# Attention and mixture-of-experts layer on one core: transfers reordered at the front, the up product moved behind the next body's first experts chunk, body 1's scores moved ahead of its second norm

## The chip, the cores and the metric

The kernel runs on one core of one Trainium2 chip. The metric is the device time in microseconds (us) of one execution. The core's engines are TensorE (PE, with its weight loads shown apart as PEld), VectorE (DVE), ScalarE (ACT), GpSimd (POOL) and SyncE (SP, which here only issues transfers).

## The reference, cut to what matters

The input holds 16 sequences of 256 tokens with 256 features, all float32.

```python
x = x + xattn(layernorm(x), ctx, query_mask, key_mask)   # rope, 16 heads on 4 key heads of 16, softmax
h0 = layernorm(x)
# the feed-forward part, for every sequence:
xc  = silu(einsum('bdl,ed->bel', causal_conv3(h0), pw_w) + pw_b)
x1  = h0 + xc
rw  = top-2 softmax weights over 8 experts of (x1 @ router_w.T + router_b)
ye  = silu(einsum('bsd,eod->bseo', x1, expert_w) + expert_b)     # all 8 experts
moe = sum_e rw * ye @ out_w.T + out_b
h   = norm_w * rmsnorm(x1 + moe)
x   = x + h + (gelu(h @ ff_down_w.T + ff_down_b) @ ff_up_w.T + ff_up_b)
```

## The kernel before

The work is a software pipeline over the sequences, written by hand: every engine has its own program, and semaphores tie them together. Nothing reorders it; the order of each engine's work is the order of its code. `pipeline` calls `body(b)` for b = -1, 0, 1, 2, 3, then loops over 4 to 13 two at a time, then calls 14, 15 and 16, and `drain` ends the work. In `body(b)` four sequences are in flight: `Fr` (sequence b+1: keys, values, the q product and rope; its operands are split into three bf16 terms and sent by small transfers to the stacks `q_stack` and `k_stack`), `A` (sequence b: `scores` in eight chunks, `maxima` of each on DVE, the transposed maxima back into the stack by a transfer, `scores_T`, exponentials, `values`), `M1` (sequence b-1: the attention's output product, the second norm, the convolution, the pointwise product, the router), `M2` (sequence b-2: eight expert chunks `experts`, their weighted sum `combine`, the output product, the rms norm, and the gelu branch), and `M3` (sequence b-3: the last addition and the store).

Body -1 also holds the front: SP issues the input and weight transfers one after another in one queue (L295 to L327), DVE builds the mask rows (`mask_rows`), POOL fills constant tiles (`later_consts`). The float32 weights are held in `w_late`, a view on the end of the scratch tile `work`; ACT writes their rounded part to `w_hi`, and DVE the remainder to `w_lo`, in two pieces: up to MIDDLE (2,064 columns), and the experts' (4,096 columns). Products run three times, on high and low parts (`mm3`, L1140 to L1142).

Names that the steps touch: `xn` is a normed input, `xT_hi` and `xT_lo` its transposed parts; `o_sb` the attention's output in two halves, written by DVE (`o0_ready`) and ACT (`o1_ready`, L578 `work<-g`); L1348 transposes it to `sc`; `on` is that output divided by its sums, `onT_hi` and `onT_lo` its transposed parts (transposes L1151 `g<-ident,work`); `hT_hi` and `hT_lo` also serve the experts' sum; `gl`, `gl_hi`, `gl_lo` are the gelu and its parts. PSUM holds `sc` (two tiles), `e_bank` (`e`) and `g_bank` (`g`). The product "down" ends a body on PE, ACT's gelu and POOL's `gl_lo` follow it, and "up" stands in the next body ahead of its first scores, in `e_bank[1]`; the second experts chunk, which reuses that bank, waits for the addition `add_up` on DVE.

## Time and profile before

| what | value |
|---|---|
| runs | 785.74, 780.27, 785.66 us; median 785.66 us |
| profiled execution | 776.34 us, its span 774.5 us |
| busy share of the span | PE 87%, PEld 60%, DVE 69%, ACT 59%, POOL 34% |
| mean granted TensorE clock | 0.957 of full speed |

The span runs from the first to the last instruction of the profiled execution. Busy time of PE counts pipelined products and is not PE at its peak. The page gives sums over the whole span; where an edit acts is read from the timeline (instructions in order of time) and from the waits.

### The profile page before, as it was taken

The numbers are of one execution on the slowest core, as the hardware profiler recorded it, in microseconds if no ns is written. First come the engines' busy times: TensorE is split into PE (matmuls) and PEld (weight loads), VectorE is DVE, ScalarE is ACT, GpSimd is POOL, SyncE is SP. The second block draws the span as 40 slices with busy tenths as digits, with TensorE's granted clock in tenths as the row PEclk, the third lists the DMA queues.
The fourth block names the chain that finished last, engine by engine and source line by source line (L and its number), as shares of the span: only waits on it lengthen the run. The fifth ranks groups of instructions, "written<-read, shape, count | busy, mean of one in ns | idle before, by whom it ended". The sixth has DMA issues, their size and how long they took to land.

```text
span 774.5 us, 13914 instructions
## 1 busy us (share of the span) xinstructions
PE 677.0 (87%) x4232; PEld 467.8 (60%) x4232; DVE 537.6 (69%) x1129; ACT 456.1 (59%) x728; POOL 265.1 (34%) x441
## 2 busy tenths in 40 slices
PE   3367689999999999999999999999989998888895
PEld 3324456665757666675757666675757665565674
DVE  6394669686876859686877869686877868483553
ACT  1334355757565665657575665657575666657543
POOL 4452141524234251524234251524243252313132
PEclk9558599999999999999999999999999999999996
DMA  4741213131221213131221213131322203000000
GB/s 134 192 94 37 50 38 57 36 70 38 55 55 38 39 50 52 37 69 36 55 52 38 39 48 52 47 59 36 57 49 39 40 23 48 23 16 1 14 15 14
DMA packets 48946, 37.63 MB, mean 49 GB/s; under 512 B 7856, under 2 KB 40016, under 8 KB 48784
## 3 DMA queue, kind: packets, MB, share of 16 engines
q1 hardware_dynamic: 47552, 36.56, 21.9%
q10 hardware_dynamic: 1360, 0.66, 0.4%
q8 instruction: 17, 0.28, 0.2%
q14 instruction: 17, 0.14, 0.1%
HBM read 16.98 MB, written 4.21 MB: 27 GB/s over the span
## 4 chain that ended last, share of the span: by engine, by line
PE 29%; issue 23%; DVE 20%; POOL 11%; ACT 6%; DMA 4%; SPq 1%; DVEq 1%; POOLq 1%; ACTq 0%
DVE mx L842 8%; DMA q_stack<-mT 4%; PE e L1140 4%; DVE work L858 3%; PE sc L1192 3%; PE e L1142 3%; PE e L1141 3%; DVE work L999 3%; ACT work L574 3%; PE g L1207 3%; POOL hot L517 2%; POOL work L526 2%; PE sc L1175 2%; PE g L1140 2%; PE e L1145 2%
## 5 line engine op out<-in xcount | busy, mean ns | idle before, releaser
L842 DVE TENSOR_REDUCE mx<-sc 128x4 f32<-128x1024 f32 x128 | 151.9, 1219 | 14.0 <-PE sc L1175 13.8
L574 ACT ACTIVATE work<-sc 128x1024 f32<-128x1024 f32 x128 | 123.7, 1021 | 8.0 <-PE sc L1192 7.3
L567 ACT ACTIVATE work<-e 128x512 f32<-128x512 f32 x120 | 71.1, 593 | 78.5 <-PE e L1145 77.6
L1140 PE MATMUL e<-w_hi,u_hi 128*128 128x512 f32 x240 | 103.9, 433 | 0.0
L1142 PE MATMUL e<-w_hi,u_lo 128*128 128x512 f32 x240 | 95.2, 397 | 0.0
L1141 PE MATMUL e<-w_lo,u_hi 128*128 128x512 f32 x240 | 94.2, 393 | 0.0
L1192 PE MATMUL sc<-q_stack,k_stack 99*128 99x512 bf16 x256 | 71.0, 389 | 21.2 <-DMA q_stack<-mT 10.6
L858 DVE SCALAR_TENSOR_TENSOR work<-work,rw 128x256 f32<-128x256 f32 x210 | 87.0, 479 | 3.6 <-ACT work L567 3.5
L1175 PE MATMUL sc<-k_stack,q_stack 97*128 97x256 bf16 x512 | 77.1, 286 | 8.9 <-DVE mx L842 8.2
L1207 PE MATMUL g<-work,v_aug 128*32 128x512 f32 x512 | 68.9, 610 | 3.2 <-ACT work L574 3.1
L1175 PEld LDWEIGHTS sc<-k_stack,q_stack 97*128 97x128 bf16 x512 | 49.7, 101 | 27.3 <-DVE mx L842 16.4
L1145 PE MATMUL e<-bias_rows,ones_b 128*128 128x512 bf16 (+1 forms) x180 | 63.8, 355 | 0.0
L473 POOL TENSOR_TENSOR cv_lo<-work,cv_hi 128x512 fp32r<-128x512 f32 x16 | 20.4, 1278 | 125.6 <-ACT cv_hi L578 125.6
L1192 PEld LDWEIGHTS sc<-q_stack,k_stack 99*128 99x128 bf16 x256 | 19.7, 98 | 68.3 <-ACT work L574 39.4
L1142 PEld LDWEIGHTS e<-w_hi,u_lo 128*128 128x128 f32 x240 | 45.1, 188 | 10.6
L483 POOL TENSOR_TENSOR work<-z,work 128x512 f32<-128x512 f32 x16 | 18.9, 1180 | 92.5 <-DVE work L1023 92.5
L1140 PEld LDWEIGHTS e<-w_hi,u_hi 128*128 128x128 f32 x240 | 45.4, 189 | 6.2
L1141 PEld LDWEIGHTS e<-w_lo,u_hi 128*128 128x128 f32 x240 | 45.5, 190 | 5.7
L834 DVE TENSOR_TENSOR hT_lo<-e,hT_hi 128x512 fp32r<-128x512 f32 x30 | 20.7, 691 | 37.4 <-ACT hT_hi L578 37.4
L578 ACT ACTIVATE onT_hi<-g 128x512 fp32r<-128x512 f32 x16 | 9.6, 597 | 54.3 <-PE g L1151 54.3
L1045 DVE SCALAR_TENSOR_TENSOR work<-e,rstd,norm_w 128x256 f32<-128x256 f32 x30 | 13.2, 480 | 38.5 <-POOL rstd L496 38.5
L1145 PEld LDWEIGHTS e<-bias_rows,ones_b 128*128 128x128 bf16 x180 | 17.3, 96 | 33.9 <-issue 32.6
(228 smaller groups left out, 1667.4 us busy)
## 6 DMA issues: line engine op xcount, KB each, us to landing
q_stack<-qk_t SPq DMA_DIRECT2D x186, 64.0 KB
xin<-in_x_tok SPq DMA_DIRECT2D x16, 256.0 KB, 3.1
ctxin<-in_ctx_T SPq DMA_DIRECT2D x16, 256.0 KB, 3.2
xres<-in_x_tok SPq DMA_DIRECT2D x16, 256.0 KB, 3.9
out_y<-work SPq DMA_DIRECT2D x15, 256.0 KB, 2.0
k_stack<-qk_t SPq DMA_DIRECT2D x96, 32.0 KB
work<-in_w_experts SPq DMA_DIRECT2D x1, 2048.0 KB, 9.3
rope_q<-in_rope_q SPq DMA_DIRECT2D x1, 512.0 KB, 3.8
```

The costliest lines, as they stand in the source:

```text
L567: s.activation(ys[:, e % 4].rearrange("p a d -> p (a d)"), e_bank[e % 2], ACT.Silu).then_inc(S["ys_ready"], 1)
L574: s.activation(probs[:, r % 2, 2 * (c % 2):2 * (c % 2) + 2].rearrange("p g n -> p (g n)"), sc[c % 2], ACT.Exp).then_inc(S["exp_ready"], 1)
L842: v.tensor_reduce(mx[:, q, R * g:R * g + R], sc[(c + 1) % 2].rearrange("p (r n) -> p r n", r=R), axis=AX.X, op=ALU.max).then_inc(S["max_re ...
L858: v.scalar_tensor_tensor(acc[:, q], src, weight, acc[:, q], ALU.mult, ALU.add).then_inc(S["comb_step"], 1)
L999: v.scalar_tensor_tensor(cv[:, k], z[:, k, tap:T + tap], conv_w[:, k, tap:tap + 1], cv[:, k], ALU.mult, ALU.add).then_inc(S["conv_step"], 1)
L1140: t.matmul(dst, l_hi, r_hi, start=start, stop=False)
L1141: t.matmul(dst, l_hi, r_lo, start=False, stop=False)
L1142: return t.matmul(dst, l_lo, r_hi, start=False, stop=stop)
L1145: return t.matmul(dst, ones_b, bias_rows[:, at:at + n], start=False, stop=stop)
L1175: last = t.matmul(sc[(c + 1) % 2][:, r * T:(r + 1) * T], q_stack[0:S_ROWS, p, R * g + r, q * P:(q + 1) * P], k_stack[0:S_ROWS, p, g], star ...
L1192: last = t.matmul(sc[c % 2][:, i * 512:(i + 1) * 512], k_stack[0:ST_ROWS, p, g, kt * P:(kt + 1) * P], q_stack[0:ST_ROWS, p, R * g + 2 * ha ...
L1207: last = t.matmul(g_bank[half][32 * g:32 * g + 32], v_aug[:, p, kt, g], probs[:, r % 2, g], start=(kt == 0), stop=(kt == NT - 1))
```

## The change

The change has three parts.

Front. SP issues the second sequence's input and context right behind the rope tables; the write of the mask rows goes behind the small loads; the experts' weights leave the front and are issued in body 0, behind a new wait until the first sequence's stacks have landed, as are body 0's input loads; the transfers of `bias_rows` (`bias_stack`) go to the end of SP's body 0. For the first stack the mask rows go first, and ACT issues six of the transfers (two from term 0 and four from term 1; before four from term 1 and two from term 2), SP the others. DVE norms the first input ahead of `mask_rows`; `late_biases` goes behind the second input's statistics. POOL fills the `k_stack` rows early and the other tiles once the first input is normed, and scales the second input (`ln1_scale(1)`) ahead of its term 2. ACT rounds the experts' weights at the end of body 0, and DVE computes their remainder in body 1 behind `mx_t`.

Up product. "down", gelu and `gl_lo` go from a body's end to the next body: on PE down stands behind the output transposes, ahead of the q product; up goes behind the first scores and the first experts chunk, and from `e_bank[1]` to `g_bank[1]`, so that it waits for the rope of q, and the attention's output product waits for `add_up`. DVE's first maximum goes ahead of `add_up`.

Body 1. Its score chunk 2 goes ahead of the attention's output product, and 5 and 6 ahead of the transposes of the second norm; the maxima follow.

```diff
@@ SP, front
             sp.dma_start(rope_k, a["rope_k"]).then_inc(S["rope_in"], 16)
-            sp.wait_ge(S["mask_ready"], 2)
-            sp.dma_start(key_dram, key_row).then_inc(S["mask_rows_out"], 16)
-            sp.dma_start(alive_dram, alive_row).then_inc(S["mask_rows_out"], 16)
+            load(1, 1)
...
-            sp.dma_start(w_late_k("experts"), a["w_experts"]).then_inc(S["wx_in"], 16)
...
+            sp.wait_ge(S["mask_ready"], 2)
+            sp.dma_start(key_dram, key_row).then_inc(S["mask_rows_out"], 16)
+            sp.dma_start(alive_dram, alive_row).then_inc(S["mask_rows_out"], 16)
@@ SP, body
-                if live(b + 2):
+                if isinstance(b, int) and b == 0:
+                    sp.wait_ge(S["q_stack_in"], 16 * Q_DMAS)
+                    sp.wait_ge(S["k_stack_in"], 16 * K_DMAS)
+                if live(b + 2) and not (isinstance(b, int) and b == -1):
                     load(b + 2, p)
+                if isinstance(b, int) and b == 0:
+                    sp.dma_start(w_late_k("experts"), a["w_experts"]).then_inc(S["wx_in"], 16)
...
-                if isinstance(b, int) and b == -1:
+                if isinstance(b, int) and b == 0:
                     bias_stack()
@@ POOL
+            def gelu_lo(m):
+                wait(pool, "gl_hi_ready", m + 1)
+                wait(pool, "up_mm", m)
+                g.tensor_tensor(gl_lo, gl, gl_hi.bitcast(F32), ALU.subtract).then_inc(S["gl_lo_ready"], 1)
...
+                if M3:
+                    gelu_lo(m3)
                 if isinstance(b, int) and b == -1:
                     ln1_scale(0)
-                    pool.wait_ge(S["ln1_rstd"], 1)
+                    pool.wait_ge(S["xn_ready"], 2)
                     later_consts()
...
+                    if isinstance(b, int) and b == -1:
+                        ln1_scale(1)
                     wait(pool, "t1_ready", n + 1)
@@ ACT
+                if M3:
+                    gelu(m3)
...
                 if A:
                     wait(act, "pv_mm", 4 * b + 4)
                     wait(act, "oT_mm", 2 * b)
                     copy(o_sb[:, 1], g_bank[1], "o1_ready")
-                if M2:
-                    act.preload_act_table(ACT.Gelu)
-                    wait(act, "dn_mm", m2 + 1)
...
+                if isinstance(b, int) and b == 0:
+                    act.wait_ge(S["wx_in"], 16)
+                    copy(w_hi[:, MIDDLE:], w_late[:, MIDDLE - EARLY:], "wx_hi_ready")
@@ DVE
                     alive()
+                    ln1_apply(0, 0)
                     mask_rows()
-                    ln1_apply(0, 0)
...
+                second = isinstance(b, int) and b == 1
+                if A:
+                    maxima(b, 0)
                 if M3:
                     add_up(m3)
-                if A:
-                    maxima(b, 0)
+                if A and not second:
                     maxima(b, 1)
...
+                if second:
+                    maxima(b, 1)
+                    maxima(b, 2)
@@ PE
+            def down(m):
+                wait(pe, "hT_lo_ready", m + 1)
+                for k in range(NK):
+                    last = mm3(e_bank[1][:, 0:T], w_k(w_hi, "down")[:, k], w_k(w_lo, "down")[:, k], hT_hi[:, k],
+                               hT_lo[:, k], k == 0, k == NK - 1)
+                last.then_inc(S["dn_mm"], 1)
...
+                if M3:
+                    down(m3)
                 if Fr:
                     wait(pe, "xT_lo_ready", n + 1)
...
+                if A:
+                    scores(b, p, 0)
+                if M2:
+                    experts(b, p, 0)
                 if M3:
+                    if Fr:
+                        wait(pe, "rope_q_step", 3 * n + 3)
                     up(m3)
-                if A:
-                    scores(b, p, 0)
-                if M2:
-                    experts(b, p, 0)
```

The order of SP's queue before, from the experts' weights to the first stack (`k_stack<-qk_t` and `q_stack<-qk_t` are the stack's transfers):

```order
L322 DMA work<-in_w_experts 128x4096
L323 DMA conv_w<-in_conv_w 128x6
L324 DMA conv_b<-in_conv_b 128x2
L325 DMA pw_b<-in_b_pw 128x2
L326 DMA down_b<-in_b_down 64x1
L327 DMA norm_w<-in_norm_w 128x256
L291 DMA xin<-in_x_tok 128x512
L293 DMA ctxin<-in_ctx_T 128x512
L356 DMA k_stack<-qk_t 16x4x256 x3
L361 DMA q_stack<-qk_t 8x16x256 x6
L365 DMA q_stack<-alive_rows 1x16x256
L366 DMA k_stack<-key_rows 1x4x256
```

And now, from the mask rows' write to the experts' weights:

```order
L327 DMA key_rows<-key_row 16x256
L328 DMA alive_rows<-alive_row 16x256
L360 DMA q_stack<-alive_rows 1x16x256
L362 DMA k_stack<-key_rows 1x4x256
L368 DMA k_stack<-qk_t 16x4x256 x3
L373 DMA q_stack<-qk_t 8x16x256 x4
L368 DMA k_stack<-qk_t 16x4x256 x2
L386 DMA k_stack<-qk_t 16x4x256
L391 DMA q_stack<-qk_t 8x16x256 x2
L292 DMA xin<-in_x_tok 128x512
L294 DMA ctxin<-in_ctx_T 128x512
L351 DMA work<-in_w_experts 128x4096
```

The mask rows' write and the experts' weights have changed sides of the first stack, and the second sequence's loads (`xin`, `ctxin` ahead of the stack before) are gone from here; those behind the stack now are the third sequence's.

DVE in body 1 before, from its first maxima (`mx<-sc`) to the silu (the last row; the ones ahead are the second norm's statistics and the convolution):

```order
L842 TENSOR_REDUCE mx<-sc 128x4 x2
L834 TENSOR_TENSOR onT_lo<-g,onT_hi 128x512
L967 TENSOR_TENSOR x<-g,xres 128x512
L972 BN_STATS st<-x 128x6 x2
L978 BN_AGGR mv<-st 128x2 x2
L981 TENSOR_SCALAR ve<-mv 128x2
L842 TENSOR_REDUCE mx<-sc 128x4 x3
L999 SCALAR_TENSOR_TENSOR work<-z,conv_w,work 128x256 x4
L842 TENSOR_REDUCE mx<-sc 128x4 x3
L1008 TENSOR_SCALAR mx_t<-mx 128x2x16
L1009 SCALAR_TENSOR_TENSOR mx_t<-mx,mx_t 128x2x16
L1023 SCALAR_TENSOR_TENSOR work<-g,pw_b,work 128x256 x4
```

And now, from behind the first maximum to the experts' remainder `w_lo`:

```order
L860 TENSOR_TENSOR onT_lo<-g,onT_hi 128x512
L868 TENSOR_REDUCE mx<-sc 128x4 x2
L995 TENSOR_TENSOR x<-g,xres 128x512
L1000 BN_STATS st<-x 128x6 x2
L1006 BN_AGGR mv<-st 128x2 x2
L1009 TENSOR_SCALAR ve<-mv 128x2
L868 TENSOR_REDUCE mx<-sc 128x4 x4
L1030 SCALAR_TENSOR_TENSOR work<-z,conv_w,work 128x256 x4
L868 TENSOR_REDUCE mx<-sc 128x4
L1040 TENSOR_SCALAR mx_t<-mx 128x2x16
L1041 SCALAR_TENSOR_TENSOR mx_t<-mx,mx_t 128x2x16
L1045 TENSOR_TENSOR w_lo<-work,w_hi 128x4096
```

Two maxima now stand between `onT_lo` and the addition to `x`, four between the statistics and the convolution, one behind it, and the remainder stands ahead of the silu.

PE at the border between two bodies before (body 2 to body 3; `e<-hT_hi,w_hi` and its like are down, `e<-wv,ctxin` the values of the next sequence, `sc<-ident,work` the output transposes):

```order
L1151 MATMUL g<-ident,xn 128x128 x4
L1140 MATMUL e<-hT_hi,w_hi 128x256
L1141 MATMUL e<-hT_lo,w_hi 128x256
L1142 MATMUL e<-hT_hi,w_lo 128x256
L1140 MATMUL e<-hT_hi,w_hi 128x256
L1141 MATMUL e<-hT_lo,w_hi 128x256
L1142 MATMUL e<-hT_hi,w_lo 128x256
L1339 MATMUL e<-wv,ctxin 128x64 x4
L1348 MATMUL sc<-ident,work 128x128 x8
```

And now:

```order
L1186 MATMUL g<-ident,xn 128x128 x4
L1384 MATMUL e<-wv,ctxin 128x64 x4
L1393 MATMUL sc<-ident,work 128x128 x8
L1175 MATMUL e<-hT_hi,w_hi 128x256
L1176 MATMUL e<-hT_lo,w_hi 128x256
L1177 MATMUL e<-hT_hi,w_lo 128x256
L1175 MATMUL e<-hT_hi,w_hi 128x256
L1176 MATMUL e<-hT_lo,w_hi 128x256
L1177 MATMUL e<-hT_hi,w_lo 128x256
```

Down has moved behind the output transposes. The up product, eight rows in all, has moved in the same way past the first scores (one group of four) and the first experts chunk (seven rows).

## Rows read from the trace of the kernel before

**Rows 1.** SP's queue up to 32 us (timeline): start us, us, engine, line
```profile
5.36 0.54 SPq L305 DMA_DIRECT2D rope_k<-in_rope_k  x1
...
11.81 0.35 SPq L308 DMA_DIRECT2D key_rows<-key_row  x1
...
17.59 0.59 SPq L322 DMA_DIRECT2D work<-in_w_experts  x1
...
21.80 0.36 SPq L291 DMA_DIRECT2D xin<-in_x_tok  x1
...
31.68 0.63 SPq L374 DMA_DIRECT2D k_stack<-qk_t  x1
```

**Rows 2.** Other engines up to 30 us (timeline; idle time before, its end in brackets)
```profile
6.89 1.97 DVE L892 TENSOR_SCALAR work<-work 16x256 f32<-16x256 f32 x1
...
11.71 0.71 DVE L879 TENSOR_SCALAR xn<-xin,mv,rstd 128x256 f32<-128x256 f32 x2
...
22.02 0.84 ACT L578 ACTIVATE qk_t<-qk 128x768 bf16<-128x768 f32 x1 [7.73 <-POOL qk L455]
...
29.73 0.75 DVE L866 BATCH_NORM_STATS2 st<-xin 128x6 f32<-128x256 f32 x2 [7.27 <-DMA xin<-in_x_tok]
```

**Rows 3.** Body 0's score maxima and second scores (timeline)
```profile
40.12 9.40 DVE L842 TENSOR_REDUCE mx<-sc 128x4 f32<-128x1024 f32 x8
...
54.13 1.89 PE L1192 MATMUL sc<-q_stack,k_stack 99*128 99x512 bf16 x4 [1.91 <-DMA q_stack<-mT]
```

**Rows 4.** Body 1, from its start to the silu (timeline)
```profile
67.33 1.06 PE L1348 MATMUL sc<-ident,work 128*128 128x128 f32 x8 [0.38 <-issue]
...
70.87 0.60 ACT L578 ACTIVATE onT_hi<-g 128x512 fp32r<-128x512 f32 x1 [3.64 <-PE g L1151]
...
77.44 0.69 DVE L967 TENSOR_TENSOR x<-g,xres 128x512 f32<-128x512 f32 x1 [3.20 <-PE g L1142]
...
84.49 1.67 DVE L999 SCALAR_TENSOR_TENSOR work<-z,conv_w,work 128x256 f32<-128x256 f32 x4 [1.48 <-ACT work L708]
...
86.90 1.26 POOL L473 TENSOR_TENSOR cv_lo<-work,cv_hi 128x512 fp32r<-128x512 f32 x1 [5.91 <-ACT cv_hi L578]
...
89.91 0.19 DVE L1009 SCALAR_TENSOR_TENSOR mx_t<-mx,mx_t 128x32 bf16<-128x32 f32 x1
...
94.30 1.66 DVE L1023 SCALAR_TENSOR_TENSOR work<-g,pw_b,work 128x256 f32<-128x256 f32 x4 [4.20 <-ACT work L733]
```

**Rows 5.** The weights' two splits, and POOL beside the second (timeline)
```profile
34.93 5.42 ACT L578 ACTIVATE w_hi<-work 128x2064 fp32r<-128x2064 f32 x2
...
53.17 4.42 DVE L1038 TENSOR_TENSOR w_lo<-work,w_hi 128x4096 fp32r<-128x4096 f32 x1
53.39 4.76 POOL L430 TENSOR_TENSOR pw<-ve,minus_half 128x2 f32<-128x2 f32 x1
```

**Rows 6.** PE from body 7 to body 8 (timeline)
```profile
366.50 1.07 PE L1348 MATMUL sc<-ident,work 128*128 128x128 f32 x8
...
369.33 0.19 PEld L1140 LDWEIGHTS e<-w_hi,gl_hi 128*128 128x128 f32 x1 [0.55 <-POOL gl_lo L529]
...
372.46 0.60 PE L1151 MATMUL g<-ident,work 128*128 128x128 f32 x4
```

**Rows 7.** ACT and DVE at the same place (timeline)
```profile
365.64 0.59 ACT L578 ACTIVATE work<-g 128x512 f32<-128x512 f32 x1
...
370.39 0.42 DVE L922 TENSOR_TENSOR rq<-g,rope_q 128x256 f32<-128x256 f32 x1
```

**Rows 8.** PE at the start of body 15 (timeline)
```profile
668.39 0.39 PE L1140 MATMUL e<-hT_hi,w_hi 128*128 128x256 f32 x1 [0.40 <-DVE hT_lo L834]
...
669.22 1.03 PE L1348 MATMUL sc<-ident,work 128*128 128x128 f32 x8
671.75 0.39 PE L1140 MATMUL e<-w_hi,gl_hi 128*128 128x256 f32 x1 [1.49 <-POOL gl_lo L529]
```

**Rows 9.** The experts' weights (page, part 6, us to landing last)
```profile
work<-in_w_experts SPq DMA_DIRECT2D x1, 2048.0 KB, 9.3
```

More of the change, by code:

```diff
@@ L581, in flat, with gelu @@
                 return x.rearrange("p k n -> p (k n)")
+            def gelu(m):
+                act.preload_act_table(ACT.Gelu)
+                wait(act, "dn_mm", m + 1)
+                wait(act, "gl_lo_ready", m)
+                s.activation(gl, e_bank[1][:, 0:T], ACT.Gelu, bias=down_b[:, 0:1]).then_inc(S["gl_ready"], 1)
+                wait(act, "gl_ready", m + 1)
+                wait(act, "up_mm", m)
+                copy(gl_hi, gl, "gl_hi_ready")
             def last_ys(i):
@@ L595, in drain @@
             def drain():
+                gelu(LAST - 1)
                 act.preload_act_table(ACT.Silu)
@@ L659, in body @@
                     copy(flat(qk_t[0]), flat(qk), "t0_ready")
+                    if isinstance(n, int) and n == 0:
+                        wait(act, "t0_ready", 1)
+                        for half in range(2):
+                            row = 4 * DH + half * HALF
+                            s.dma_start(q_stack[row:row + HALF, o], qk_t[0][:, half]).then_inc(S["q_stack_in"], 16)
                 if M2:
@@ L674, in body @@
                     if isinstance(n, int) and n == 0:
-                        for term, ready in ((1, "t1_ready"), (2, "t2_ready")):
-                            wait(act, ready, 1)
-                            for at, t in enumerate(Q_TERMS):
-                                for half in range(2):
-                                    if t == term:
-                                        row = at * DH + half * HALF
-                                        s.dma_start(q_stack[row:row + HALF, o],
-                                                    qk_t[t][:, half]).then_inc(S["q_stack_in"], 16)
+                        wait(act, "t1_ready", 1)
+                        for at in (2, 3):
+                            for half in range(2):
+                                row = at * DH + half * HALF
+                                s.dma_start(q_stack[row:row + HALF, o], qk_t[1][:, half]).then_inc(S["q_stack_in"], 16)
                 if M2:
@@ L981, in body @@
                     v.tensor_scalar(ve2, mv2[:, :, 1], LN_EPS, None, ALU.add).then_inc(S["ln2_ve"], 1)
-                if A:
+                if A and not second:
                     maxima(b, 2)
@@ L988, in body @@
                     maxima(b, 4)
+                if second:
+                    maxima(b, 5)
+                    maxima(b, 6)
                 if M2:
@@ L1001, in body @@
                 if A:
-                    maxima(b, 5)
-                    maxima(b, 6)
+                    if not second:
+                        maxima(b, 5)
+                        maxima(b, 6)
                     maxima(b, 7)
@@ L1032, in body @@
                     ln1_stats(b + 2, p)
+                if isinstance(b, int) and b == -1:
+                    late_biases()
                 if isinstance(b, int) and b == 0:
@@ L1222, in experts @@
                 elif e == 1:
-                    wait(pe, "y_ready", m)
+                    wait(pe, "gl_ready", m)
                 else:
@@ L1377, in body @@
                     experts(b, p, 1)
+                second = isinstance(b, int) and b == 1
+                if second:
+                    scores(b, p, 2)
                 if M1:
-                    if isinstance(b, int) and b == 1:
+                    if second:
                         pe.wait_ge(S["w_lo_ready"], 1)
@@ L1384, in body @@
                         wait(pe, "rope_q_step", 3 * n + 3)
+                    if M3:
+                        wait(pe, "y_ready", m3 + 1)
                     for q in range(NT):
@@ L1389, in body @@
                     experts(b, p, 2)
-                if A:
+                if A and not second:
                     scores(b, p, 2)
@@ L1398, in body @@
                     experts(b, p, 4)
+                if second:
+                    scores(b, p, 5)
+                    scores(b, p, 6)
                 if M1:
@@ L1403, in body @@
                     experts(b, p, 5)
-                if A:
+                if A and not second:
                     scores(b, p, 5)
@@ L1479, in body @@
                     transposes(g_bank[0], xn, "xT_mm")
-                if M2:
-                    wait(pe, "hT_lo_ready", m2 + 1)
-                    for k in range(NK):
-                        last = mm3(e_bank[1][:, 0:T], w_k(w_hi, "down")[:, k], w_k(w_lo, "down")[:, k], hT_hi[:, k],
-                                   hT_lo[:, k], k == 0, k == NK - 1)
-                    last.then_inc(S["dn_mm"], 1)
             pipeline(pe, body)
```

91 lines of the change are left out of this document (45 added, 46 removed).

## The prediction

> **What bounds the kernel now.** I read the page first, for where the span is not one steady stretch, and then the timeline of four places: the first 40 us, body 1, the border between two bodies of the loop, and the start of the last bodies. In the loop PE is close to full, and an edit there counts twelve times, but only by the idle time on PE that it removes or adds: there the reader looks for the few tenths in brackets behind PE's rows [rows 6]. The front is different: there nearly all engines wait, and SP's queue sets the pace. SP issues the rope tables until 5.90 and then stands until 11.81 for the mask rows; only at 21.80 does it come to the second sequence's input [rows 1]. DVE waits 7.27 us for that input at 29.73 [rows 2]. Body 0 and body 1 are chains through DVE: eight maxima in 9.40 us, then a transfer of the maxima that PE waits for [rows 3], and in body 1 DVE stands 3.20 us before the addition to x, 1.48 before the convolution and 4.20 before the silu [rows 4].
>
> **The front, in steps.** DVE's mask rows go behind the first norm. They stood from 6.89 to 11.71 (the first of them alone took 1.97 us), so the first `xn` starts 4.8 earlier [rows 2]. PE, ACT and DVE behind it only follow, and their other inputs are issued by 5.90 [rows 1], so the first term is ready at 22.86 - 4.8 = 18.0 [rows 2].
>
> SP no longer stands for the mask rows. Between 11.81 and 21.80 it issued for 9.99 us; without the experts' weights that is 9.4 [rows 1]. The two new loads cost 0.4 each, like the one at 21.80. So the queue, with the mask rows' write at its end, is through at 5.90 + 0.8 + 9.4 = 16.1. The landing of that write, for which SP waits, I put at 2 us, my estimate from 1.91 that PE waits for another small transfer [rows 3]; bounds 1 and 3. Two mask transfers, then twelve pieces of the stack on SP (ACT issues the other six) at 0.64 each [rows 1] are 9.0: from 18.1 to 27.1, and with 2 us of landing the stack is there at 29.1. The first two terms are ready before SP comes to them. Term 2 now waits on POOL behind the second input's scaling; I have it at about 23, and SP reaches it at 25.
>
> The q product of the second sequence must be ready too. From the statistics at 29.73 to the first maximum it took 10.4 [rows 2, 3]. The statistics can now run right behind the first rope, at about 16, since the input is issued at 6; POOL's scaling stands behind the rest of term 0, and ACT's six issues stand ahead of the second `xT_hi`, for which I add 3: a first maximum at 29.4. The stack gives 29.1, and a chunk of scores takes 0.7, somewhat under half of the 1.89 that four products of twice the width take [rows 3]: 29.8, so the stack decides. Against 40.12 [rows 3] this is **10.3 earlier**. The maxima and their transfer keep their lengths, so the second scores start at 43.8 for 54.13 [rows 3]. Bounds: 6, if SP's small issues or landings each cost the upper value, and 12, if the queue is faster and the q product earlier.
>
> Nothing late comes up behind it. `bias_stack`, twelve issues at 0.64, is 7.7 us on SP at the end of body 0, behind the second stack; it holds back the fourth sequence's loads, which body 1 needs only at its end, and is itself needed for body 1's output product, over 10 us later, so I cost it at nothing. If its cover went it would cost 7.7. The new wait of SP in body 0 holds back the third sequence's loads and the second stack; both are needed only in later stretches.
>
> **Body 1.** `onT_lo` no longer stands behind the second maximum (9.40 / 8 = 1.18 us [rows 3]), so the output product and the addition to x come 1.2 earlier, and two maxima, 2.4 us, fill the 3.20 us hole [rows 4]. Behind the statistics four maxima replace three and the 1.48 hole: 4.7 for 3.5 + 1.5, so 0.3 less; but PE's transposes of the second norm now stand behind the chunk 6 scores, which wait for a maximum; I give 0.6 back. The convolution starts about 0.9 earlier. Behind it stands one maximum for three, 2.4 less: `mx_t` comes 3.3 earlier than 89.91 [rows 4]. The experts' split moves here. ACT's part is 5.42 x 4096 / 6160 = 3.6 [rows 5] and falls into the 3.64 that ACT stood before `onT_hi` [rows 4]: nothing, if ACT comes out as before. DVE's remainder, 4.42 [rows 5], falls into the 4.20 before the silu [rows 4] and delays it by about 0.3. So **3.0 earlier**; bounds 0 and 4.
>
> Here a shared resource matters. POOL's power on two columns, a small step, took 4.76 us while DVE's remainder ran 4.42 beside it [rows 5]: POOL stood until DVE was done. In body 1 `cv_lo` on POOL (1.26 us, at 86.90 [rows 4]) comes out near DVE's remainder. By my times `cv_lo` starts 0.9 earlier, at 86.0, and the remainder behind `mx_t` at 86.8, so POOL goes first and DVE waits until 87.3, which is within the 0.3 and some slack behind the silu. The other order is a rival below. The Trainium skill (SBUF — State Buffer, Who interferes with whom) says that a DVE instruction with two SBUF inputs contends with a GpSimd instruction that reads SBUF, and that issue order decides who blocks; the trace agrees, with the 4.76.
>
> **The loop.** Before, PE waits 0.55 for `gl_lo` ahead of up [rows 6]. That goes, since up now stands behind a score chunk and an expert chunk. What is late next is `o1`: ACT's copy ends at 366.23 [rows 7]. PE's output transposes started at 366.50 with down ahead of them [rows 6]; down takes 0.83 [rows 8], so without it PE is there at 365.67 and waits until about 366.3, 0.6. Body 1, which never had a down there, shows the same wait on PE, 0.38 [rows 4]. All else between there and the `on` transposes at 372.46 is the same PE work in another order. So each body gives 0.55 and takes 0.6 to 0.65: a loss of **0.1**, over the twelve bodies 3 to 14 **1.2**. Up also needs the rope of q, for its new bank. That ended at 370.81 [rows 7]. I put it 0.3 later, at 371.1, since q is up to 0.6 later and DVE, whose order ahead of it is the same, gains some of that back. The `on` transposes at about 372.5 less up itself, some 1.1 (my estimate, eight products of 256 columns, against 0.83 for the six of down), put PE at up at 371.4. The gelu chain starts with down, 3 us ahead of that, and before the change it took less than 3 us from `o1` to up's start (366.23 to 369.33 [rows 6, 7]), table load included. So neither makes PE wait, but the margin is small. Bounds for a body: 0.55 gained, if `o1` costs nothing, and 0.4 lost.
>
> In bodies 15 and 16 there is no q product to cover the gelu, and PE waits 1.49 for `gl_lo` in each (body 15 is shown [rows 8]; there are two such). The wait goes; the one for `o1` takes 0.4 of it. **2.2 earlier** in all, bounds 1 and 3. The drain has the same order as before.
>
> **Sum.** 10.3 + 3.0 - 1.2 + 2.2 = 14.3. The profiled execution took 776.34 (span 774.5 and 1.8 around it), so it would take 762.0. The three runs have a median of 785.66, 1.2% above the profiled one, and lie between 780.27 and 785.74. I take the same ratio, 762.0 / 776.34 = 0.982, on the median: **771**. About 1%, 7.9 us, is what a measurement of this kernel can tell from no change.
>
> **Rivals.** (1) The experts' weights get in the way. They now start at about 30 and landed 9.3 us after issue [rows 9], at 39.5; the transfer of body 0's maxima is issued at about 40.5. If they take twice as long behind the two input loads and beside the second stack, PE waits 6 us more: 777. For it speaks that the margin is 1 us, against it that at 17.59 [rows 1] they also shared the transfer engines. The Trainium skill (DMA: Bandwidth & Descriptors, Issuing engines are not separate DMA queues) says that transfers of all queues run on the same 16 engines and interleave, so ACT's queue gives the maxima no way around. No row here shows the two at once.
>
> (2) In body 1 DVE's remainder starts ahead of `cv_lo`. POOL then stands 4.4, and the pointwise product with it; the 3.0 is gone and about 1 more: 775.
>
> (3) Up waits for less than I think, or the `o1` wait vanishes, since ACT comes to `o1` earlier: 12 x 0.55 = 6.6 gained and not 1.2 lost: 763.
>
> (4) Slower than before. The place is up's wait for the rope of q in each looped body. If DVE's rope ends 0.3 later than I put it, PE begins to stand there, and `add_up` then runs into the second maximum ahead of `onT_lo` (0.69, as the addition to x, an operation of its size [rows 4]). The other terms sum to 15.5, so from 1.3 us per body the change gains nothing, and from 2.0 it is slower by 1%. The whole rope, 1.4 (my estimate: its last step is 0.42 [rows 7], its first twice as wide), and `add_up` in every body give 2.1: 25 less 15.5 is 9.5 slower, 795. Against it speaks that the rope ended 1.7 ahead of the `on` transposes before [rows 6, 7] and that up alone stands between.
>
> (5) The front moves, but the second input's chain decides at 35 and not the stack: 776.
>
> **How the numbers follow.** Forecast 0.58 (766 to 776); rival 1 0.11; 2 0.10; 3 0.12; 4 0.04; 5 0.05. The range, 762 to 779, takes in rivals 2, 3 and 5 and most of 1, and the 5 us by which runs differ. Faster by over 1% means below 777.8: the forecast, 2, 3, 5 and a part of 1, less what the runs' spread can hide, 0.86. Within 1%: 0.10. Slower by over 1%: 0.04.
>
> **What would show it.** In the profile after: SP without a gap between 6 and 16; DVE's second statistics near 16; the first maximum near 30 and the second scores near 44; body 1 some 3 us shorter between its output transposes and `mx_t`, with `cv_lo` at 1.3 and not at 5; in the loop a wait of half a us ahead of the output transposes and none ahead of up, at an unchanged length of a body; bodies 15 and 16 one us shorter each. It would be wrong if PE shows idle time ahead of up or of the attention's output product that was not there, if the maxima's transfer in body 0 waits much over 2 us, or if the runs of the changed kernel lie nearer to or farther from its profile than before.

## The result, and the profile after

| | kernel before | changed kernel |
|---|---|---|
| runs of the first comparison, median (lowest to highest) | 784.9 us (780.27 to 785.74) | 773.34 us (768.61 to 775.01) |
| ratio of the runs, 95% interval | | 0.9879 [0.9842, 0.9916] |
| two later comparisons, medians | 781.14 and 781.92 us | 770.32 and 771.6 us |
| their ratios | | 0.9839 [0.976, 0.9919] and 0.9857 [0.9814, 0.9901] |
| profiled execution, its span, mean granted clock | 776.34, 774.5, 0.957 | 775.01, 773.1, 0.949 |

The change is worth 10 to 12 us or 1.2 to 1.6%, against a forecast of 14.3 us or 1.8%. The two profiled executions, however, differ by only 1.3 us. Where the rest lies is read from marks in the two timelines, and not from the spans: first the front and body 1.

Timeline of the changed kernel, front to the start of body 2 (start us, us, engine, line; idle time before and its end in brackets):

```profile
14.71 0.43 SPq L327 DMA_DIRECT2D key_rows<-key_row  x1
14.83 0.74 DVE L892 BATCH_NORM_STATS2 st<-xin 128x6 f32<-128x256 f32 x2
20.15 1.63 POOL L505 TENSOR_TENSOR qk_t<-qk_r,qk_t 128x768 bf16<-128x768 f32 x1
20.40 2.23 DVE L905 TENSOR_SCALAR xn<-xin,mv,rstd 128x256 f32<-128x256 f32 x2 [3.45 <-POOL rstd L451]
25.63 1.30 SPq L391 DMA_DIRECT2D q_stack<-qk_t  x2
33.22 1.87 PE L1210 MATMUL sc<-k_stack,q_stack 97*128 97x256 bf16 x8 [5.05 <-DMA q_stack<-qk_t]
34.27 9.42 DVE L868 TENSOR_REDUCE mx<-sc 128x4 f32<-128x1024 f32 x8 [4.71 <-PE sc L1210]
43.94 0.19 DVE L1041 SCALAR_TENSOR_TENSOR mx_t<-mx,mx_t 128x32 bf16<-128x32 f32 x1
45.07 0.68 ACTq L759 DMA_DIRECT2D q_stack<-mT  x1
51.49 1.89 PE L1227 MATMUL sc<-q_stack,k_stack 99*128 99x512 bf16 x4 [5.10 <-DMA q_stack<-mT]
65.50 1.06 PE L1393 MATMUL sc<-ident,work 128*128 128x128 f32 x8 [0.38 <-issue]
69.04 0.60 ACT L597 ACTIVATE onT_hi<-g 128x512 fp32r<-128x512 f32 x1
73.80 0.69 DVE L995 TENSOR_TENSOR x<-g,xres 128x512 f32<-128x512 f32 x1 [0.26 <-PE g L1177]
80.46 1.67 DVE L1030 SCALAR_TENSOR_TENSOR work<-z,conv_w,work 128x256 f32<-128x256 f32 x4
82.88 1.26 POOL L492 TENSOR_TENSOR cv_lo<-work,cv_hi 128x512 fp32r<-128x512 f32 x1 [5.53 <-ACT cv_hi L597]
84.21 0.19 DVE L1041 SCALAR_TENSOR_TENSOR mx_t<-mx,mx_t 128x32 bf16<-128x32 f32 x1
84.31 4.42 DVE L1045 TENSOR_TENSOR w_lo<-work,w_hi 128x4096 fp32r<-128x4096 f32 x1
88.65 1.65 DVE L1059 SCALAR_TENSOR_TENSOR work<-g,pw_b,work 128x256 f32<-128x256 f32 x4
102.56 1.06 PE L1393 MATMUL sc<-ident,work 128*128 128x128 f32 x8 [0.38 <-issue]
```

SP and the second input do what was forecast: the mask rows go out at 14.71, the second statistics run at 14.83. But SP issues the last piece of the first stack by 26.93 and PE gets the stack only at 33.2. The first maximum is 5.9 earlier than in [rows 3] and not 10.3. Then the transfer of the maxima, for which PE stood 1.91 [rows 3], makes it stand 5.10: the second scores are only 2.6 earlier, body 1's output transposes 1.8. In body 1 the holes of DVE and ACT in [rows 4] are closed (0.26 for 3.20 ahead of `x`, none ahead of the convolution and the silu, none before `onT_hi`; in two later profiles, e6 and e12, 0.46 and 0.80 stay ahead of the convolution), `cv_lo` runs ahead of the remainder at its usual 1.26, and body 2 starts 5.6 earlier than before (102.56 for 108.12).

PE's timeline at the border from body 7 to body 8, and at the start of body 15, in the changed kernel:

```profile
360.56 1.09 PE L1393 MATMUL sc<-ident,work 128*128 128x128 f32 x8 [0.74 <-ACT work L597]
...
365.52 0.47 PE L1175 MATMUL g<-w_hi,gl_hi 128*128 128x256 f32 x1
...
662.67 1.07 PE L1393 MATMUL sc<-ident,work 128*128 128x128 f32 x8 [0.76 <-issue]
...
666.27 0.39 PE L1175 MATMUL g<-w_hi,gl_hi 128*128 128x256 f32 x1
```

The wait ahead of up [rows 6, 8] is gone, and one ahead of the output transposes has come, as forecast. It is 0.53 to 0.74 in bodies 4, 6, 8, 10 and 12 and 0.38 in the odd ones between them.

The last 70 us of both kernels, in stretches. Each line gives the stretch, its length, the busy us of PE, PEld, DVE, ACT and POOL with their numbers of instructions, TensorE's granted clock as a share of full speed, the busy share of the transfer engines, and GB/s. The changed kernel:

```profile
700.00:720.00 20.00, 18.81 (x110) 13.20 (x102) 8.81 (x22) 13.29 (x22) 5.24 (x11) 1.00 0.04 14
720.00:740.00 20.00, 16.30 (x75) 13.90 (x74) 7.92 (x23) 5.81 (x14) 6.41 (x15) 0.69 0.00 0
740.00:760.00 20.00, 17.02 (x85) 12.62 (x84) 10.57 (x22) 10.43 (x18) 3.04 (x5) 0.93 0.04 14
```

The kernel before:

```profile
720.00:740.00 20.00, 16.06 (x95) 12.41 (x93) 12.15 (x30) 9.27 (x21) 3.82 (x5) 1.00 0.00 1
740.00:760.00 20.00, 18.17 (x96) 13.23 (x95) 12.38 (x28) 10.57 (x20) 7.16 (x17) 1.00 0.04 14
```

Body 16's output transposes start at 703.09 in the changed kernel and at 711.09 before: 8.0 us ahead. From there to the end it takes 70.0 us and not 63.4. In that stretch PE runs at a granted clock of 0.50 (1.2 GHz) from about 728 to 741, which the profile of before does not show until 763. The fall comes in PE's wait of 2.77 us for `hT_lo`; the kernel before has the same wait, of 2.78, and no fall there. PE's first product behind that wait, in the changed kernel and in the kernel before:

```profile
728.03 0.58 PE L1175 MATMUL e<-w_hi,hT_hi 128*128 128x256 f32 x1 [2.77 <-DVE hT_lo L860]
```

```profile
736.59 0.38 PE L1140 MATMUL e<-w_hi,hT_hi 128*128 128x256 f32 x1 [2.78 <-DVE hT_lo L834]
```

So 6.6 of the 8.0 us were given back at the end, and the question is whether that was the change's doing.

Marks of all profiled kernels (start us; "oT" is the first output transpose of a body; the last column is the time from body 16's oT to the end):

| kernel | first maximum | second scores | oT 1 | oT 2 | oT 14 | oT 16 | to the end |
|---|---|---|---|---|---|---|---|
| before | 40.12 | 54.13 | 67.33 | 108.12 | 627.10 | 711.09 | 63.4 |
| before, again (e7) | 41.47 | 55.00 | 68.37 | 109.16 | 628.32 | 712.38 | 63.5 |
| changed | 34.27 | 51.49 | 65.50 | 102.56 | 620.90 | 703.09 | 70.0 |
| changed, again (e6) | 35.99 | 51.54 | 65.30 | 102.91 | 621.56 | 703.77 | 63.2 |
| changed, third (e12) | 36.22 | 54.48 | 67.94 | 106.21 | 624.76 | 707.00 | 66.5 |
| front alone (e1) | 35.18 | 52.38 | 66.63 | 107.49 | 626.41 | 710.47 | 65.3 |
| loop alone (e2) | 41.52 | 55.48 | 68.86 | 109.62 | 627.98 | 710.18 | 63.0 |
| body 1 alone (e3) | 42.06 | 55.74 | 69.70 | 106.76 | 625.79 | 709.77 | 65.3 |
| experts behind (e4) | 36.28 | 51.31 | 64.78 | 103.03 | 621.54 | 703.73 | 66.5 |
| experts behind, again (e11) | 35.62 | 51.30 | 65.85 | 103.49 | 621.85 | 704.07 | 70.1 |
| stack split back (e5) | 37.42 | 54.39 | 68.54 | 106.23 | 624.62 | 706.81 | 67.4 |
| both edits (e8) | 37.98 | 53.90 | 67.30 | 105.61 | 624.12 | 706.34 | 66.6 |
| second stack held (e9) | 35.68 | 48.82 | 63.23 | 100.81 | 619.37 | 701.75 | 67.4 |
| four more pieces (e10) | 39.22 | 57.14 | 70.96 | 108.38 | 626.85 | 709.37 | 63.0 |

### The profile page after: what moved, and what is told of

Read it like the earlier page. It is cut to its first block, busy times and chain, and to the rows that moved or that the text cites. A ratio compares the mean times of both kernels' runs of the same rounds, so it can differ in the third digit from the quotient of the medians.

```text
span 773.1 us, 13940 instructions
## 1 busy us (share of the span) xinstructions
PE 680.3 (88%) x4232; PEld 471.7 (61%) x4232; DVE 535.2 (69%) x1129; ACT 456.3 (59%) x728; POOL 260.4 (34%) x441
## 4 chain that ended last, share of the span: by engine, by line
PE 40%; DVE 20%; issue 18%; ACT 7%; DMA 6%; SPq 4%; POOL 3%; DVEq 1%; ACTq 1%; POOLq 0%
DVE mx L868 9%; PE g L1242 5%; DMA q_stack<-mT 5%; ACT work L593 4%; PE sc L1227 4%; PE g L1175 4%; DVE work L884 3%; PE e L1175 3%; PE g L1177 3%; PE g L1176 3%; PE e L1177 3%; PE e L1176 3%; DVE work L1030 3%; PE sc L1210 2%; PE sc L1393 2%
## 5 line engine op out<-in xcount | busy, mean ns | idle before, releaser
L1180 PE MATMUL e<-bias_rows,ones_b 128*128 128x512 bf16 (+1 forms) x150 | 55.6, 371 | 0.0
L478 POOL TENSOR_TENSOR qk_r<-qk,qk_t 128x768 f32<-128x768 f32 x16 | 26.4, 1647 | 32.6 <-ACT qk_t L597 32.6
L1180 PEld LDWEIGHTS e<-bias_rows,ones_b 128*128 128x128 bf16 x150 | 14.5, 97 | 32.7 <-issue 32.7
```

The source lines that it names most:

```text
L478: g.tensor_tensor(qk_r, qk, qk_t[0], ALU.subtract).then_inc(S["r1_ready"], 1)
L1180: return t.matmul(dst, ones_b, bias_rows[:, at:at + n], start=False, stop=stop)
```

## The experiments

The theory from the two traces: the front gains 5.9 us and gives most of it back to transfers, body 1 gains some 3.5, the loop and its last bodies 2 to 3, and the drain's loss is not the change's. The rivals are in the expectations.

**The three parts, each alone on the kernel before.** The edits are those of the change; of the first

```diff
+            load(1, 1)
...
-            sp.dma_start(w_late_k("experts"), a["w_experts"]).then_inc(S["wx_in"], 16)   # to SP's body 0
```

> The front part alone on the kernel before; up product and body 1 as before. By the theory that the first scores gain 5.9 us and the transfer of the maxima then gives 3.2 of it back, body 1's output transposes start near 65.5 (67.33 before), body 2's near 106 (108.12), and the median is about 2 us under the kernel before (ratio 0.997). By the rival that the front is worth the 10.3 of the prediction and that something else in the changed kernel took it, the second scores start near 44 and the time falls by about 10 (ratio 0.987).

Measured 779.24 us against 781.76: 0.9957 [0.992, 0.9993]. The second scores start at 52.38 and body 1's oT at 66.63; body 1 keeps its 40.86 us. The front is worth some 2 to 3 us (2.5 by the medians, 1.9 by body 1's oT against the mean of the kernels with the old front), and 10 lies outside the interval.

```diff
-                    last = up_half(e_bank[1][:, q * D:(q + 1) * D], q)
+                    last = up_half(g_bank[1][:, q * D:(q + 1) * D], q)
...
+                if M3:
+                    down(m3)      # behind the output transposes, no longer at the end of the body
```

> The move of the down and up products alone. By the theory read from the two traces, bodies 3 to 14 gain under 1 us in all and bodies 15 and 16 1.8: 2 to 3 us under the kernel before (ratio 0.997). By the prediction's term, minus 1.2 and plus 2.2: 1 us. By the rival that the whole wait ahead of up is saved in each body, 6.6 and 2: 8 to 9 us (ratio 0.989).

Measured 776.61: 0.9947 [0.9912, 0.9981]. From oT 2 to oT 14 it takes 518.36 (518.98 before), from oT 14 to oT 16 82.20 (83.99), and 0.55 less in body 16 up to the pointwise product. That is 3.0 by marks, at the upper end of the theory's 2 to 3. The medians differ by 5.2, in an interval that runs from 1.5 to 6.9 us; the 8 to 9 of the rival are outside it.

```diff
+                if second:
+                    scores(b, p, 5)
+                    scores(b, p, 6)      # ahead of the second norm's transposes; 2 ahead of the output product
```

> The order of body 1's scores and maxima alone, without the front's change. By the theory that body 1 became 3.7 us shorter through this order, body 1 takes about 37 us from output transposes to output transposes (40.79 before), and the time falls by 3.5 to 4 (ratio 0.995). By the rival that part of the 3.7 came from the split of the experts' weights, which the front's change moved there, it is 1 to 2 us.

Measured 777.57: 0.997 [0.9937, 1.0003]. Body 1 is 37.06 us long in the trace, as in the changed kernel, and the weights' split is not there: the order alone does it. That rests on the trace, since the interval of the runs takes in no change at all. The ratios of the three parts multiply to 0.9875, the changed kernel's are 0.9839 to 0.9879; help or harm to each other does not show, but each part has an uncertainty of some 3 us.

**What holds up the maxima's transfer.** First the experts' weights, by moving them behind the second stack:

```diff
-                if isinstance(b, int) and b == 0:
-                    sp.dma_start(w_late_k("experts"), a["w_experts"]).then_inc(S["wx_in"], 16)
...
                 if isinstance(b, int) and b == 0:
+                    sp.dma_start(w_late_k("experts"), a["w_experts"]).then_inc(S["wx_in"], 16)
                     bias_stack()
```

> The changed kernel with the experts' weights issued in body 0 behind the second stack's last piece and no longer ahead of its first. By the theory that these 2 MB push the second stack's pieces onto the maxima's transfer, PE waits about 2 us for that transfer (5.10 in the changed kernel), the second scores start near 48.3 (51.49), and the time is about 3 us under the changed kernel, some 15 under the kernel before (ratio 0.981). By the rival that the second stack's own pieces, now issued at the same time as the maxima's transfer, hold it up, the wait stays at 4 to 5 and the time does not change.

Measured 767.79: 0.9824 [0.9788, 0.9859], the time that the theory gave. But the trace does not show its reason: PE's wait is 2.91, while the second scores start at 51.31, where the changed kernel has them. The first maximum came 2.0 later here, so that the shorter wait only made up for it. So it ran once more, beside the changed kernel.

> The changed kernel with the experts' weights behind the second stack once more, against the changed kernel on the same chip. Its first profile showed no earlier second scores (51.3 against 51.5), yet its median was some 3 to 5 us under the changed kernel's. By the theory that only the granted clock of the drain made that difference, the two medians lie within 1.5 us of each other. By the rival that the experts' place is worth 3 us, this one is 2.5 us or more below.

Measured 773.94: 0.9872 [0.9831, 0.9913], against 0.9857 of the changed kernel in the same comparison (e12). The 3 us of e4 have not come again, and the theory's 1.5 us was missed too, the other way. As a gain of time e4's edit is not shown.

Then the second stack itself: SP waits behind its term 0 until the maxima have landed. The experts' weights, no longer ahead of the stack, are issued behind that wait.

```diff
                     for term, ready in ((0, "t0_ready"), (1, "t1_ready")):
+                        if isinstance(b, int) and b == 0 and term == 1:
+                            sp.wait_ge(S["m_rows_in"], 16)
+                            sp.dma_start(w_late_k("experts"), a["w_experts"]).then_inc(S["wx_in"], 16)
```

> The changed kernel with SP's body 0 in another order: behind term 0 of the second stack SP waits until the maxima's transfer has landed, then issues the experts' weights, and only then terms 1 and 2 and the residual's load. So far the stretch from the maxima's last step to the second scores took 7.6, 5.9, 7.3 and 7.5 with the experts' weights ahead of the second stack, 5.4 and 6.3 with them behind it, and 4.4 and 3.9 in the kernel before. By the theory that the second stack's own pieces and the residual's load hold up the rest, the stretch falls to about 4, the second scores start 1 to 3 us earlier than the 51.5 of the changed kernel, and body 1's output transposes near 63.5. By the rival that a small transfer takes 5 to 6 here whatever else moves, the stretch stays above 5. Bodies 1 and 2 must not become longer, or the gain is gone.

Timeline of this kernel, body 0:

```profile
45.35 0.19 DVE L1042 SCALAR_TENSOR_TENSOR mx_t<-mx,mx_t 128x32 bf16<-128x32 f32 x1
48.82 1.89 PE L1228 MATMUL sc<-q_stack,k_stack 99*128 99x512 bf16 x4 [1.02 <-DMA q_stack<-mT]
```

From the start of the maxima's last step to the second scores it takes 3.5 us. In kernels with the experts' weights ahead it took 7.6 (changed), 5.9 (e6), 8.6 (e12) and 7.5 (e1); with them behind, 5.4 (e4) and 6.0 (e11); before, 4.4 and 3.9 (e7). The means are 7.4, 5.7, 4.1 and 3.5: of the 3.3 us that the change loses there, the weights' place is about 1.7, and what SP issues behind term 0 (the second stack's later pieces and the residual's load) accounts for the rest and for a little of what the kernel before spent too. The kernels that follow below fit in: 7.3 (e5) and 8.3 (e10) with the weights ahead, 6.3 (e8) with them behind. But e6's 5.9 lies among the values with the weights behind, so the division is rough. In the kernel before SP issued such pieces beside the maxima as well, four of them at 51.05 against 50.91 for the maxima; why they cost more in the changed kernel is not shown. Body 1's oT comes at 63.23 and body 16's at 701.75, the earliest of all. The median is 771.26, 0.9832 [0.9787, 0.9877]; beside 771.6 of the changed kernel that is no difference that can be told. Its execution lost 4 us in the drain (67.4 for 63.4), with the clock at 0.50 from about 726 to 740.

**What sets the first stack's landing.** First I undid the new sharing between SP and ACT:

```diff
-                                if t == term and not (isinstance(n, int) and n == 0 and at >= 2):      # SP
+                                if t == term and not (isinstance(n, int) and n == 0 and term > 0):
...
-                    wait(act, "t0_ready", 1)      # ACT: two pieces of term 0
...
+                        wait(act, "t2_ready", 1)      # ACT: two pieces of term 2, behind term 1
```

> The changed kernel with the first stack's transfers shared out as before: SP issues all of term 0, ACT the four of term 1 and the two of term 2 (changed: ACT two of term 0 and four of term 1, SP the two of term 2 at its end). In the changed kernel ACT's queue was through at 28 and SP's pieces went on alone to 33, at 0.13 MB in 2 us. By the theory that one queue's pieces go one after another and SP's queue is the long one, moving the last two to ACT lets both end together, and the first maximum comes 1 to 2.5 earlier than 34.3. By the rival that all pieces share one rate (0.13 to 0.16 MB in 2 us also while both queues ran), the stack lands at 33 to 35 as in the changed kernel and nothing is gained, within 1 us.

```profile
37.42 9.42 DVE L867 TENSOR_REDUCE mx<-sc 128x4 f32<-128x1024 f32 x8 [7.09 <-PE sc L1209]
```

Measured 774.74: 0.9883 [0.9798, 0.9969]. The first maximum comes later, at 37.4 (37.98 in e8), and not earlier: both expectations fail. One rate for all pieces still explains it, by what I had left out: ACT's two term-0 pieces in the changed kernel start at 17.16, when little else moves; held until term 2, their 128 KB are added at the end, 1.8 us at 70 KB per us.

> The changed kernel with both edits: the experts' weights behind the second stack's last piece, and the first stack's transfers shared out as before. By the theory that both waits are mended, the first maximum comes 1 to 2.5 earlier than with the first edit alone (36.3) or than in the changed kernel (34.3), PE waits 2 to 3 for the maxima's transfer, and the median is 1 to 2.5 under the 767.8 of the first edit alone. By the rival that the stack's pieces share one rate, it equals the first edit alone within 1 us.

Measured 773.63: 0.9871 [0.9786, 0.9957]; it shows the later first maximum of e5 once more.

Then the rate by itself: ACT sends its four term-1 pieces a second time, into a place that is written anew later.

```diff
+                        for at in (2, 3):
+                            for half in range(2):
+                                row = at * DH + half * HALF
+                                s.dma_start(q_stack[row:row + HALF, p], qk_t[1][:, half]).then_inc(S["extra_in"], 16)
```

> The changed kernel, in which ACT sends its four term-1 pieces a second time, into the place of the second stack, which is written anew later: 256 KB more, behind ACT's own pieces; SP's issues are untouched. The first maximum came at 34.3, 36.0, 35.2 and 36.3 in the kernels with this order. By the theory that all pieces share one rate of 0.13 to 0.16 MB in 2 us, it comes 3 to 4 later, near 39. By the rival that SP's own queue or the latency of its last piece sets the landing, it stays within 34 to 36.5.

DMA view of the changed kernel from 16 to 36 us (40 slices: busy share of the transfer engines in tenths, and GB/s; then the queues: q1 is SP's, q10 ACT's):

```profile
DMA  3200041051466566667776666666666200004698
GB/s 78 84 2 0 0 116 32 9 151 43 102 162 59 65 83 50 76 53 103 88 107 53 77 51 77 52 74 51 85 93 59 24 8 2 0 0 98 225 402 344
...
q1 hardware_dynamic: 1749, 1.22, 33.5%
q10 hardware_dynamic: 816, 0.39, 13.6%
```

The kernel with four more pieces, 16 to 40 us (slices of 0.6 us), and its first maximum:

```profile
GB/s 79 67 0 0 0 120 9 154 61 50 138 69 82 51 69 62 85 95 80 67 53 67 56 67 65 55 67 54 68 53 52 68 96 66 21 7 0 0 79 246
```

```profile
39.22 9.42 DVE L875 TENSOR_REDUCE mx<-sc 128x4 f32<-128x1024 f32 x8 [7.37 <-PE sc L1217]
```

The seven kernels with this order have their first maximum at 34.3 to 36.3, on average 35.6; with 256 KB more, and SP issuing the same pieces (the last by 27.75, in the seven by 26.93 to 27.58), it comes at 39.2. In the changed kernel all pieces together move at 60 to 80 GB/s, averaged over 2 us, from 22 us on, whether both queues have work (up to 28 us) or SP's alone. So in this order of the program the rate decides, not the issuing and not the last piece's latency. What sets the rate is not shown.

**The two kernels again**, for second profiles.

> The changed kernel once more, for a second profile and more timed runs. By the theory that its front and loop are fixed and its drain is not, body 16's output transposes start within 2 us of 703.1, and from there to the end it takes 63 to 70 us, by how long the granted clock stands at 0.50 between 724 and 745; the median is 770 to 774. By the rival that the change made the drain longer, it takes 70 again at any granted clock.

Measured 770.32: 0.9839 [0.976, 0.9919]. The same stretches of this execution's drain:

```profile
700.00:720.00 20.00, 18.35 (x107) 12.83 (x108) 8.59 (x21) 13.68 (x22) 5.76 (x14) 1.00 0.04 14
720.00:740.00 20.00, 15.90 (x98) 12.74 (x98) 11.11 (x28) 9.13 (x20) 7.54 (x16) 1.00 0.00 0
740.00:760.00 20.00, 15.48 (x80) 11.54 (x80) 10.57 (x22) 8.74 (x18) 4.04 (x8) 0.86 0.06 20
```

The same program, at full clock up to 754, needs 63.2 us from body 16's oT to the end, as the kernel before. So the changed program does not need the 6.6 us. Whether its order makes the fall of the clock likelier is another question, and no run was made for it. Of the ten traces with the new place of down and up, seven have a clock of 0.50 for 10 to 14 us, from some 25 us behind body 16's oT (66.5 to 70.1 to the end), and three have no fall there (63.0 to 63.2). Of the four with the old place, two (e1, e3) have one of 3.4 us (65.3), and two none (63.4 and 63.5). This rival stays open.

> The kernel before once more, for a second profile: its first one, 776.34 us, was faster than all 25 of its runs in the last comparison (778.49 to 787.58). By the theory that the first profile had no drop of the granted clock in its drain and others do, the drain here takes 65 to 70 us (63.4 in the first) with a stretch at 0.50 before 760, and body 16's output transposes start within 2 us of 711.1. By the rival that the front varies, they start 3 us or more later and the drain takes 63.

Its time was 777.71 us, its drain 63.5. Here the theory failed: no drop of the clock before some 764 in this one either. Both profiled executions of the kernel before are faster than all its other runs in the four comparisons (778.49 us and up), and I have no trace of one of those. The front varies by 1.0 us between the two.

> The changed kernel a third time, as the partner of the two runs ahead. By the theory that the change is worth some 9 us (3 at the front, 3.5 in body 1, 2.5 in the loop and its last bodies), its ratio to the kernel before is 0.986 to 0.990. By the prediction's sum of 14.3 it is 0.982.

Measured 771.6: 0.9857 [0.9814, 0.9901], as the theory of about 9 us gives; the prediction's 0.982 is just inside this interval and just outside that of the first comparison.

## Why the prediction was right, and where not

The time (771 forecast; 773.34, then 770.32 and 771.6 measured) and the direction were right. The sum behind them was too large in its first term, and the base too high. By the marks, means of the kernels with the old and the new form of each part:

| term | forecast | measured |
|---|---|---|
| first maximum earlier | 10.3 | 5.9 (41.29 to 35.42) |
| second scores earlier | 10.3 | 2.6 (55.09 to 52.47) |
| body 1's start earlier | 10.3 | 2.2 (68.57 to 66.34) |
| body 1 shorter | 3.0 | 3.3 (40.80 to 37.50) |
| body 2 and the looped bodies 3 to 14 | -1.2 | 0.8 (0.5 up to oT 14, 0.34 in body 14) |
| bodies 15 and 16 | 2.2 | 2.0 (1.47 and 0.55) |
| sum | 14.3 | 8.3 |

**Front.** The mis-sized step is "with 2 us of landing the stack is there at 29.1". The issues ended where I had put them (26.93 for 27.1), term 0 was ready at 17.13 (forecast 18.0), the q product was done before the stack, as forecast. But 960 KB in small pieces at some 70 GB/s are 14 us, from 19 to 33, whatever the pace of the issues. I had reckoned the stack by SP's 0.64 per issue and never divided its bytes by a rate; the timeline of before hid that, since there the q product ran to 38.6 and the scores followed it without a wait for the stack.

The second failed step is "The maxima and their transfer keep their lengths". Rival 1 named the place and the sign: PE waited 5.10, and "much over 2 us" was among the text's signs of being wrong. It put the cost at 6 and the cause on the experts' weights alone; the cost was 3.3, and about half of it is theirs. The other half I had not reckoned with: the second stack's own pieces, issued from 34.51 on, stand in the way of the maxima. I had asked only when the second stack is needed ("both are needed only in later stretches"), not what it keeps waiting. By the Trainium skill (DMA: Bandwidth & Descriptors, Issuing engines are not separate DMA queues) transfers run on the same 16 DMA engines and interleave, whichever engine started them, so ACT's queue gives the maxima no way around; the trace agrees, with 5.10 in the changed kernel and 1.02 with SP's pieces held back.

**Body 1** came out in its sum and in most steps: `mx_t` 3.9 earlier behind the output transposes in the first profile and 3.2 on average over three (forecast 3.3), ACT's rounding of 3.63 just ahead of `onT_hi` at 69.04, `cv_lo` before the remainder, the silu 0.05 later behind `mx_t` (forecast 0.3). Two steps made up for each other. The convolution started 1.6 earlier behind the output transposes, on average over three (forecast 0.9). The stretch from it to `mx_t` became 1.7 shorter and not 2.4, since DVE's small step just ahead of `mx_t`, 0.18 in both profiles of the kernel before, took 0.87 in all three of the changed kernel: at 83.30 it began beside `cv_lo` and ended with it (84.17 and 84.14). The collision with POOL that the prediction looked for at the remainder came one step ahead of it.

**Loop.** Both waits were as forecast, 0.55 gone and one ahead of the output transposes come, but the new one is 0.38 in every second body, on average about what was saved. A body's length is 43.4 (43.5 before). The rope of q ends at 365.17 (its last step at 364.76 takes 0.41) and up starts at 365.52, so the margin was the 0.3 that I gave it, and rival 4 did not come. The stretch from `o1` to up's start before, which the prediction calls less than 3 us, is 3.1 by its own two times; nothing hung on it, since `gl_lo` was ready at 364.30, 1.2 ahead of up. Rivals 2, 3 and 5 did not come either: `cv_lo` took 1.26, the loop gained 0.8 and not 6.6, and the second input's q product was done at 28.16, 5 us ahead of the stack.

**From the profile to the runs.** The step "I take the same ratio" rested on a median of three runs, 785.66; later medians of that kernel are 781.14 to 781.92. With 781.5 and the 8.3 of the marks one gets 773, with 14.3 one would have got 767. So the forecast's 771 lies so near the result because a gain too large met a base too high; that part of it is luck. The runs differ by some 2 us more (10 to 12) than the marks. The mean granted clock, on record for most of the runs, goes with it in part. At 0.957, where both traced executions of the kernel before lie (776.34 and 777.71), two more of its runs took 778.56 and 778.71, and three of the changed kernel 767.82, 768.61 and 771.05: the means are 8.7 apart, near the marks. Below 0.955 the kernel before took 780.0 to 790.4. But its seven runs at 0.964 to 0.970 took 778.5 to 783.7, so the clock is not all, and since no slower run of the kernel before was traced, where the rest lies stays open. The text had named this sign: the runs of the changed kernel lie around its profiled times (775.01, 768.85, 775.37), those of the kernel before above them.

No version was found that is surely faster than the changed kernel; e9 has the earliest marks, by 1.3 to 5.3 us at body 16, without a time that can be told apart.

## What to carry to other kernels

A transfer made of many pieces ends at its bytes over the rate of such pieces, or at the last issue plus a landing, whichever is later; the first must be worked out even where the trace of before hides it, and its rate is no constant: here it was 60 to 80 GB/s in one order of the program and 112 to 127 in the other, from 30 to 36 us (both averaged over 2 us). A transfer chain that is moved earlier moves its tail as well: ask onto whose small, urgent transfer that tail now falls. And two single profiles are compared by marks along the work, since one drop of TensorE's clock near the end can hide most of a gain, here 6.6 of 8.0 us.

## What was not expected of the hardware

The stack's pieces (ACT's six: 0.39 MB in 816 packets) moved at 60 to 80 GB/s with the transfer engines 50 to 80% busy, while the input loads and the experts' weights reached up to 402 GB/s right after them. In the kernel before the same stack ran faster from 30.5 to 35.5 us, at 87 to 148 GB/s in slices of 0.45 us; why is open.

The granted clock fell to 0.50 in the drain at 728 in one execution of the changed kernel, at 733 in another, and not before 754 in a third. The first two falls came some 25 us behind body 16's output transposes, one in PE's wait for `hT_lo` and one 1 us behind it; the third execution had the same wait, of 2.78 us, and no fall near it.

DVE's two `xn` of the second input took 2.23 us at 20.40, while POOL ran 1.63 from 20.15, and 0.73 at 7.14. The Trainium skill (SBUF — State Buffer, Who interferes with whom) says that `tensor_scalar` on DVE can use a port pair that it shares with GpSimd, and that the one that issues first keeps it for its whole instruction; the trace agrees, since 2.23 is the 1.38 that POOL had left at 20.40, the 0.73 of the two alone, and 0.1. It cost nothing here, as the stack landed later.
